# Two steps of the opening moved: when ScalarE scales the bias bands, and when VectorE takes the third weights' maximum

**Profile.** One profiled execution on the slowest core, in us unless ns is written; L12 is line 12 of the kernel. 1 busy time (PEld: TensorE's weight loads), 2 busy tenths in 40 slices (PEclk: granted clock), 3 DMA queues, 4 the chain that ended last, 5 costly groups with the idle time before them and its releaser, 6 DMA issues.

```text
span 2115.4 us, 76117 instructions
## 1 busy us (share of the span) xinstructions
PE 2054.7 (97%) x29965; PEld 1388.0 (66%) x29965; DVE 1883.9 (89%) x4973; ACT 1768.0 (84%) x2671; POOL 1800.9 (85%) x1492
## 2 busy tenths in 40 slices
PE   4999999999999999999999999999999999999997
PEld 2566666666666666666666666666666666666676
DVE  6898889999999999999999999999999998888867
ACT  4889988888888888888888888888888888888865
POOL 3678888988988988988988988988988988888883
PEclk9999999999999999999999999999999999999999
DMA  7111122313223322223322323323223322222271
GB/s 185 42 52 52 52 65 72 82 50 74 65 67 74 82 52 72 65 65 77 82 50 74 65 65 77 79 50 77 65 65 77 77 52 66 58 58 69 62 148 37
DMA packets 337924, 147.98 MB, mean 70 GB/s; under 512 B 173344, under 2 KB 336800, under 8 KB 337568
## 3 DMA queue, kind: packets, MB, share of 16 engines
q1 hardware_dynamic: 337568, 143.12, 28.4%
HBM read 25.04 MB, written 43.06 MB: 32 GB/s over the span
## 4 chain that ended last, share of the span: by engine, by line
PE 53%; DVE 28%; issue 10%; POOL 3%; ACT 2%; DMA 2%; SPq 1%; DVEq 1%; POOLq 0%; ACTq 0%
PE score_ps L826 10%; DVE row_max L1971 7%; PE misc L779 7%; PE misc L916 6%; PE misc L918 5%; PE misc L917 5%; PE max_ps L873 5%; PE score_ps L832 3%; DVE v_calc L1944 3%; DVE tail L2022 3%; DVE score_ps L1989 3%; PE misc L797 2%; PE misc L949 2%; POOL probs L2768 2%; PE misc L954 2%
## 5 line engine op out<-in xcount | busy, mean ns | idle before, releaser
L2768 POOL TENSOR_TENSOR probs<-probs_f,probs 128x1024 f16<-128x1024 f32 (+3 forms) x704 | 1119.4, 1601 | 198.4 <-ACT probs L1443 193.5
L1423 ACT ACTIVATE probs_f<-score_ps,score_unit 128x1024 f32<-128x1024 f32 (+3 forms) x704 | 620.5, 881 | 240.0 <-DVE score_ps L1989 111.1
L1971 DVE TENSOR_REDUCE row_max<-max_ps 128x2 f32<-128x1024 f32 (+1 forms) x634 | 624.6, 1002 | 5.5 <-PE max_ps L882 5.3
L1443 ACT CAST probs<-probs_f 128x1024 f16<-128x1024 f32 (+3 forms) x704 | 574.2, 816 | 17.8
L916 PE MATMUL misc<-v_pair,probs 128*128 128x65 f16 x4608 | 439.3, 193 | 0.8 <-DVE o_norm L2001 0.5
L917 PE MATMUL misc<-v_pair,probs 128*128 128x64 f16 x4608 | 438.2, 193 | 0.0
L918 PE MATMUL misc<-v_pair,probs 128*128 128x65 f16 x4608 | 437.4, 193 | 0.0
L916 PEld LDWEIGHTS misc<-v_pair,probs 128*128 128x128 f16 x4608 | 416.7, 97 | 26.6 <-issue 19.4
L917 PEld LDWEIGHTS misc<-v_pair,probs 128*128 128x128 f16 x4608 | 417.7, 97 | 0.7
L918 PEld LDWEIGHTS misc<-v_pair,probs 128*128 128x128 f16 x4608 | 417.9, 97 | 0.0
L779 PE MATMUL misc<-xT,w_split 128*128 128x512 f16 x1512 | 361.1, 381 | 0.9 <-DVE v_calc L1944 0.9
(11 more groups left out here) (291 smaller groups left out, 3731.3 us busy)
## 6 DMA issues: line engine op xcount, KB each, us to landing
v_pair<-v_calc SPq DMA_DIRECT2D x64, 516.0 KB, 3.9
o_scratch<-o_stage SPq DMA_DIRECT2D x128, 256.0 KB, 3.3
xh<-x SPq DMA_DIRECT2D x56, 128.0 KB, 3.0
x_res<-x SPq DMA_DIRECT2D x56, 128.0 KB, 3.0
out<-tail SPq DMA_DIRECT2D x56, 128.0 KB, 1.7
shift_all<-shift_row SPq DMA_DIRECT2D x256, 1.0 KB
probs<-wqkv SPq DMA_DIRECT2D x3, 1024.0 KB, 7.7
probs<-band_scratch SPq DMA_DIRECT2D x8, 144.0 KB, 3.9
```

Of the source, the lines that this page charges most:

```text
L1423: nc.scalar.activation(dst, score_ps[t % 2][:, :, 0:width], ACT.Exp, scale=score_unit[:]).then_inc(exp_done, 1)
L1443: nc.scalar.copy(dst, src).then_inc(hi_done, 1)
L1971: last = dve.tensor_reduce(dst[:, :, i % 4:i % 4 + 1], tile[:, :, col:col + width], AX.X, ALU.max)
L2768: pool.tensor_tensor(low, copy_of(par + ahead, t)[:, 0:2 * width], high, ALU.subtract).then_inc(lo_done_pool, 1)
```

**Old kernel.**

| what | value |
|---|---|
| time, median of 3 runs | 2115.11 us (2114.58 to 2115.66) |
| span of the profiled execution | 2115.4 us |
| TensorE busy | 2054.7 us, 97% |
| VectorE busy | 1883.9 us, 89% |
| GpSimd busy | 1800.9 us, 85% |
| ScalarE busy | 1768.0 us, 84% |
| TensorE busy, 32 to 38 us | 0.00 of 6 us |
| TensorE busy, 90 to 122 us | 32.00 of 32 us |

**Task.**

```python
bias = rel_table[jnp.clip(pos[None, :] - pos[:, None] + 16, 0, 32)].transpose(2, 0, 1)
q, k, v = (jnp.einsum('btc,hcd->bhtd', layernorm(x), W) for W in (Wq, Wk, Wv))
scores = jnp.where(causal, q @ k.T / 8 + bias, -inf)
x = x + layernorm(softmax(scores) @ v @ Wp + bp)
xn = layernorm(x); prev = xn shifted by one token
r = sigmoid((mu_r * xn + (1 - mu_r) * prev) @ W_r.T)
key = square(relu((mu_k * xn + (1 - mu_k) * prev) @ W_k.T))
out = x + layernorm(r * (key @ W_v.T))
```

**Change tried.** On ScalarE the scaling of the first pair's `band` moves from behind the first cast to behind the third. The scaling of the first two heads of `bandT` moves from before the fourth cast (`k1` of the first pair) to behind the casts of the second pair. On VectorE the maximum of the third weights moves from before four blocks' low parts and the low parts of `q0` and `k0` to behind them.

```diff
             def opening_part():
                 high_part("q0", -1, 0, -2)
-                scale_band(slice(0, 1))
                 high_part("k0", -1, 0, -2)
                 high_part("q1", -1, 0, -2)
-                scale_bandT(slice(0, 2))
+                scale_band(slice(0, 1))
                 high_part("k1", -1, 0, -2)
                 split_rest(1)
                 split_rest(0)
@@
                 split_values()
                 high_part("k0", -1, 1, -1)
                 high_part("k1", -1, 1, -1)
+                scale_bandT(slice(0, 2))
                 split_rest(2)
                 head_parts(-2)
                 values_high("v0", -1, 0)
@@
             head_low(3, 3 * P, head_ps[3])
             def opening_part():
                 first_shift_unit()
-                find_top(2)
                 head_low(4, 4 * P, head_ps[0])
                 head_low(5, 5 * P, head_ps[1])
                 head_low(6, 6 * P, head_ps[2])
@@
                 root_step("xh", 0, 0)
                 low_part("k0", -1, 0, -2)
+                find_top(2)
                 root_step("xh", 0, 1)
                 low_part("q1", -1, 0, -2)
                 low_part("k1", -1, 0, -2)
```

**Outcome.** Change in run time: -0.21%.

The changed kernel takes 2110.94 us, median of 18 runs (2109.59 to 2113.2), beside 2115.77 us for the kernel before (18 runs on the same chip, 2114.22 to 2116.56). The ratio is 0.9979, 95% interval 0.9973 to 0.9985: 4.8 us less. The profiled execution has a span of 2109.0 us.

A forecast was written before the change was run, and what follows sets the result against it. The prediction took the last cast of keys, held on ScalarE by bandT's late load, to bound the opening. It summed 5.1 + 0.6 - 0.5 = 5.2 us, so 2115.1 - 5.2 = 2109.9 us, range 2106.8 to 2113.0 us.

The forecast's parts named there:

- The wait of the last cast for `bandT`'s load bounds the opening: Opening, ScalarE: it stands 5.0 us at bandT's scaling, so TensorE's first maxima wait 6.4 us for the last keys' cast.
- VectorE reaches the maxima at 33.7 instead of 38.8 us, 5.1 us earlier: Opening, VectorE: low keys' part to 30, maximum to 32.3, two low parts to 33.7 us; 5.1 us earlier.
- the last products begin 1 us sooner: Opening, TensorE: x's last transposed block is finished before the third weights' maximum, so products of 29.07 us begin near 28.
- The maximum of 2.29 us fits between two low parts on VectorE: Opening, VectorE: the third weights' maximum follows the low keys' part, ending at 32.3 us, before two low parts of 0.69 us.
- 0.6 us from fewer slow products behind TensorE's shorter pause: TensorE behind the opening's pause: a shorter pause avoids part of the slow products, a gain of 0.6 us.
- 0.5 us given back because the scaling now stands ahead of the casts of values: ScalarE, casts of values: bandT's 0.54 us scaling now precedes them, VectorE already waits 0.55 us; 0.5 us charged.
- The lead reaches the end: Whole kernel after the opening: all hangs on it by dependencies, none on a fixed time, so 5.2 us reaches the end.

**Why the prediction was right, and where its terms were off.**

The forecast was 2109.9 us, from a sum of 5.2 us; measured were 2110.94 us and a gain of 4.8 us. Of the 1.0 us between the two times, 0.7 us lies in the start: the forecast counted from 2115.11 us, the median of three runs, and 18 runs of the kernel before gave 2115.77 us.

The main cause of the outcome is the scaling of the first two heads of `bandT`, which in the kernel before stood ahead of the last cast of keys in ScalarE's list and waited 5.0 us for its load. All first maxima depend on that cast. With only this scaling moved behind the second pair's casts, and nothing else changed, the kernel took 2110.17 us beside 2116.11 us (ratio 0.9971, interval 0.9959 to 0.9982). With the two other moves and without this one it took 2115.82 us (0.9999, 0.9989 to 1.0008).

Point by point:

- The wait of the last cast for `bandT`'s load bounds the opening: right. The cast moved from 37.53 to 31.14 us. In all three traces in which the scaling stood in its old place the first maxima start 1.97 or 1.98 us after its load landed, with the two other moves made or not.
- VectorE reaches the maxima at 33.7 instead of 38.8 us, 5.1 us earlier: the mechanism held, the size was read from one execution. The changed kernel reached them at 33.87 and 34.37 us in its two traces, the kernel before at 39.06 and 38.07 us. The means (34.12 and 38.57 us) lie 4.4 us apart. The load's landing alone went from 37.09 to 36.10 us between the two traces of the same kernel, and the changed kernel no longer waits for it. This is the term that was too large, by 0.7 us between these means; single pairs of traces give 3.7 to 5.2 us.
- The transposed blocks' low parts come sooner with the third weights' maximum behind them, so the last products begin 1 us sooner: this step failed. With only the maximum put back in its old place they began at 28.70 us, against 28.34 and 28.82 us in the two traces of the changed kernel; over all eight traces of the kernels here they began on the mean at 28.80 us with the maximum in its old place and at 28.62 us with it moved. The maximum did hold the block up where it stood ahead: in those four traces the products began 3.66 or 3.67 us after the maximum did. But with it moved, the block they wait for was itself late: the products of the first keys ahead of its transposition took 2.28 and 2.52 us in the changed kernel, 1.46 and 1.72 us in the two traces of before.
- The maximum of 2.29 us fits between two low parts on VectorE: it was counted into the sum, rightly, but it should have been seen as a price. In the new place VectorE has no pause from it to the maxima, which start at 33.87 us; in the old place, with the rest of the change kept, they start at 32.75 us. The times don't resolve this (2110.99 and 2111.03 us).
- 0.6 us from fewer slow products behind TensorE's shorter pause: no row stood behind this size, and it is not shown. From the first maximum to VectorE's scale of the third weights it is 8.99 and 9.52 us in the two traces before and 8.36 and 9.08 us in the two after: 0.5 us less between the means. Over all eight traces the gain is 0.1 us: with `bandT`'s scaling in its old place the mean is 8.99 us (8.46, 8.99, 9.52), with it moved 8.87 us (8.36, 8.36, 8.38, 9.08, 10.18). The granted clock accounts for it. In the three traces in which it was 1.00 from 32 to 42 us the stretch took 8.36 to 8.38 us; the other five had a lowered clock there. TensorE's long pause, over 5 us, always brought that, the shorter one in two traces of five.
- 0.5 us given back because the scaling now stands ahead of the casts of values: this step failed. From VectorE's scale of the third weights to its first low part of values it is 6.33 us in both traces before and 6.44 us in both after, 0.1 us more; and to the first exponential of step 0 it is 10.54 to 10.55 us in all four, so nothing is left of it. The scaling put ScalarE's next cast back by 0.44 us, but ahead of the casts of values ScalarE also needs a block that GpSimd normalises, which ends 2.54 us after the casts of keys begin in both kernels. That slack took up most of it. Only VectorE's wait had been looked at.
- The lead reaches the end, since all behind hangs on it by dependencies: right. The lead of the first trace of the changed kernel over the first of before, read at the first exponential of a step, is 4.92 us in step 3 and 5.26 us in step 62. What else moves it on the way, up to 1.5 us, comes and goes between executions and is told in the last section.

In the two traces of each kernel the sum is 4.4 + 0.5 - 0.0 = 4.9 us; the times gave 4.8 us in one set and 5.1 us in the other (2116.11 less 2111.03). The two mis-sized terms, 0.7 us too much from the first maxima and 0.5 us charged for nothing, mostly cancelled, so the sum came out better than its parts; and that the two traces of each kernel show near 0.6 us for the slow products is luck as well.

**What to carry to other kernels.**

In an engine's list, an instruction whose data come late from memory holds up every one behind it. Look for the wait on a transfer that stands directly ahead of an instruction which others wait for, and put the late one where its data have surely landed, if its own reader is later still. Before a sum is built on a wait that ends with a transfer, take the landing from more than one execution: here it moved by 1 us. And a reduction that looks free in an idle stretch isn't so in the next slot: moved out of about 2 us of waiting, it stood in front of the maxima.

**What the runs showed of the hardware.**

A VectorE instruction of 6x6 elements, reading and writing SBUF, took 0.22 us in two of the eight traces and 1.27 us in six. The columns are those of the timeline; first the changed kernel, where it was long:

```profile
109.75 1.27 DVE L2083 TENSOR_SCALAR y<-ident,y 6x6 f32<-6x6 f32 x1
...
109.86 1.14 POOL L2774 TENSOR_TENSOR o_stage<-o_norm,o_stage 128x512 f16<-128x512 f32 x1
```

and the kernel with `bandT`'s scaling moved alone, where it was short:

```profile
108.27 0.22 DVE L2083 TENSOR_SCALAR y<-ident,y 6x6 f32<-6x6 f32 x1
...
108.40 1.15 POOL L2774 TENSOR_TENSOR o_stage<-o_norm,o_stage 128x512 f16<-128x512 f32 x1
```

The long one ends at 111.02 us, within 0.02 us of the end of GpSimd's instruction (111.00 us); the short one is done by 108.49 us. VectorE's row begins first in all eight traces, by 0.09 to 0.11 us in the six with the long instruction and by 0.11 and 0.13 us in the two with the short one, so some 10 ns seem to decide whether VectorE goes first or sits out GpSimd's whole instruction, and 1.05 us of lead is lost or kept. The Trainium skill, "SBUF — State Buffer", says under "Who interferes with whom" that VectorE in a mode that uses two ports contends with GpSimd: whoever issues first gets the pair that they share for the whole instruction, and the other fully blocks. The ends in these traces agree with that; the starts do not show GpSimd first. That the two engines met at this port, and not elsewhere, was not tried by itself.

TensorE's pace changed between executions of one kernel. Between 32 and 38 us the changed kernel had a granted clock of 1.00 in its first trace and of 0.72 in its second. The windows of the two traces, first the first:

```profile
32.00:38.00 6.00, 4.34 (x42) 1.95 (x38) 6.00 (x10) 5.78 (x5) 3.22 (x2) 1.00 1.11 299
```

```profile
32.00:38.00 6.00, 3.98 (x30) 1.88 (x30) 5.97 (x9) 4.53 (x4) 2.73 (x1) 0.72 1.12 290
```

(Columns: stretch, its length, busy time of TensorE, its weight loads, VectorE, ScalarE and GpSimd with counts, granted clock, share of the DMA engines, GB/s). In both TensorE had stood still for about 1.7 us ahead of the second group of maxima. The six products behind that group took 1.47 us in the one and 2.29 us in the other, so part of them ran at the 1.2 GHz level; in the trace with the band's scaling put back, where the granted clock was 0.50 from 34 to 38 us, they took 2.74 us. The Trainium skill, "TensorE: Matmul & The Clock Gate", Part 1, says that the throttled clock is the default and activity releases it; the traces agree in so far as the lowered clock between 32 and 42 us stands only behind idle time of TensorE (1.67 to 6.4 us).

It was not always so long. In two of the eight traces the granted clock fell once more, late in the kernel, where it was 1.00 in the two traces of the changed kernel and in the first of before (0.57 from 2011 to 2015 us with the third weights' maximum put back, 0.60 from 2016 to 2020 us with `bandT`'s scaling left in its old place), after idle times of 0.45 to 0.93 us, and the lead of these executions fell by 1.5 and 1.4 us there.

The products of the first keys took 1.46, 1.72, 1.46 and 1.46 us in the four traces with the third weights' maximum in its old place and 2.28, 2.17, 2.52 and 2.52 us in the four with it moved. TensorE's list is the same in all, and why it should depend on a VectorE instruction stays open; that it does is not shown either, since eight traces are few.
